# Gate logits of a GNN-FFN kernel as f32 products with tokens on the output partitions

**Profile.** How to read it: one execution, slowest core, us unless ns; L and a number is a source line. 1 busy time by engine, 2 the same in 40 slices (tenths; PEclk the granted TensorE clock), 3 DMA queues, 4 the chain that set the end, 5 groups by cost and what they waited for, 6 DMA issues and landing times.

```text
span 693.3 us, 14585 instructions
## 1 busy us (share of the span) xinstructions
PE 518.7 (75%) x5341; PEld 381.6 (55%) x5341; DVE 462.9 (67%) x1106; ACT 365.0 (53%) x625; POOL 354.9 (51%) x257
## 2 busy tenths in 40 slices
PE   2377987979797697979979995710499989698850
PEld 2245655646565464545535544510499989688850
DVE  7645757757576665786358767778679987787610
ACT  3954544635464464565255406540078978687730
POOL 1087888787878878700000000230257787878742
PEclk9989999999999999999999997755589999999985
DMA  8468788799978888725200034532169998834432
GB/s 198 151 172 221 207 203 214 199 203 205 218 212 204 210 200 211 186 81 203 102 0 1 1 121 135 195 110 101 29 206 265 280 269 240 247 71 72 67 41 34
DMA packets 75290, 108.89 MB, mean 157 GB/s; under 512 B 32139, under 2 KB 36803, under 8 KB 75246
## 3 DMA queue, kind: packets, MB, share of 16 engines
q0 software_dynamic: 43712, 53.95, 33.4%
q1 hardware_dynamic: 30364, 53.80, 26.1%
q10 hardware_dynamic: 1170, 0.55, 0.4%
HBM read 95.25 MB, written 12.79 MB: 156 GB/s over the span
## 4 chain that ended last, share of the span: by engine, by line
PE 27%; POOL 24%; DMA 18%; issue 14%; DVE 9%; ACT 6%; POOLq 0%; ACTq 0%; SPq 0%; DVEq 0%
PE bank L1250 13%; POOL pair L443 9%; DMA out<-rows_z,idx 8%; POOL big L443 7%; POOL out L462 5%; DMA pair<-node_rows,edge_home 4%; PE bank L1231 4%; DMA big<-node_rows,edge_home 4%; POOL big L453 3%; PE bank L1266 2%; PE bank L1216 2%; PE bank L1209 2%; DMA big<-token_rows,idx 2%; PE bank L1218 1%; ACT rows_z L528 1%
## 5 line engine op out<-in xcount | busy, mean ns | idle before, releaser
L1250 PE MATMUL bank<-big,pair 128*128 128x156 f16 (+2 forms) x1824 | 171.4, 254 | 12.9 <-DVE big L1115 6.4
L891 DVE SCALAR_TENSOR_TENSOR big<-bank,big 125x512 f16<-125x512 f32 x170 | 117.0, 689 | 80.0 <-ACT big L574 78.2
L574 ACT ACTIVATE big<-bank 125x512 f16<-125x512 f32 x170 | 101.5, 597 | 126.2 <-PE bank L1231 126.2
L1250 PEld LDWEIGHTS bank<-big,pair 128*128 128x128 f16 x1824 | 139.4, 100 | 40.7 <-DVE big L1115 8.7
L443 POOL DMA_INDIRECT big<-node_rows,edge_home x90 | 110.7, 1230 | 57.4 <-issue 55.6
L443 POOL DMA_INDIRECT pair<-node_rows,edge_home x80 | 97.0, 1213 | 24.4 <-issue 23.2
L473 POOL TENSOR_TENSOR big<-aggT,big 125x512 f16<-125x512 f32 x10 | 11.3, 1154 | 158.8 <-ACT big L636 158.8
L462 POOL DMA_INDIRECT out<-rows_z,idx x32 | 70.2, 2194 | 38.1 <-issue 20.3
L453 POOL DMA_INDIRECT big<-token_rows,idx x32 | 62.5, 1953 | 49.4 <-DVE idx L1104 40.9
L1209 PEld LDWEIGHTS bank<-edge_home,big 125*128 125x128 f16 x1400 | 66.3, 99 | 38.3 <-issue 6.3
L1231 PE MATMUL bank<-pair,ident_scaled 126*125 126x512 f16 x160 | 52.3, 410 | 27.4 <-DMA pair<-node_rows,edge_home 27.3
(11 more groups left out here) (207 smaller groups left out, 877.5 us busy)
## 6 DMA issues: line engine op xcount, KB each, us to landing
raw<-in_L_ffn_w SPq DMA_DIRECT2D x14, 1024.0 KB, 7.3
edge_home<-in_L_ffn_w SPq DMA_DIRECT2D x6, 1024.0 KB, 7.1
xs_home<-in_L_ffn_w SPq DMA_DIRECT2D x6, 1024.0 KB, 7.0
aggT<-in_L_ffn_w SPq DMA_DIRECT2D x6, 1024.0 KB, 7.7
pair<-in_edge_attr SPq DMA_DIRECT2D x36, 140.0 KB
raw<-in_L_gnn_W SPq DMA_DIRECT2D x16, 256.0 KB, 5.8
xs_home<-in_x SPq DMA_DIRECT2D x5, 448.0 KB
node_rows<-big SPq DMA_DIRECT2D x5, 448.0 KB
```

The lines of the kernel that those rows point to most:

```text
L574: act.activation(msg[:, b * J + j, 0, :], bank[j][0:P, :], ACT.Relu).then_inc(msg_hi, 1)
L891: dve.scalar_tensor_tensor(out=msg[:, b * J + j, 1, :], in0=bank[j][0:P, :], scalar=0.0, in1=msg[:, b * J + j, 0, :], op0=ALU.max, op1=ALU ...
L1250: last = pe.matmul(bk, weights(i, k), values(j, k), start=(begin and p == k == 0), stop=(end and p == 2 and k == n - 1), skip_group_check= ...
```

**Starting point.**

| | before |
|---|---|
| median of 3 runs | 710.45 us |
| the profiled execution's own time | 695.55 us |
| its span | 693.3 us |
| PE, DVE, ACT, POOL busy | 518.7, 462.9, 365.0, 354.9 us |
| mean granted TensorE clock | 0.905 |
| chain that ended last | PE 27%, POOL 24%, DMA 18%, issue 14%, DVE 9%, ACT 6% |

**Reference program.**

```python
x = x + gnn(x)                              # (1250, 512)
h = (x - mean(x)) / sqrt(var(x) + 1e-5)     # per row
logits = h @ gate_weight                    # (1250, 512) @ (512, 16)
affinity = softmax(logits, axis=-1)
# each expert takes the 156 tokens of highest affinity, runs
# gelu(rows @ w1 + b1) @ w2 + b2 on them and adds the result, weighted, to x
```

**Patch.** The f16 halves of the gate weights and of the turned rows go. ScalarE copies the turned tile to SBUF as f32; TensorE takes it as the stationary operand and moves the 16 f32 columns of the gate, so that the result has tokens on its partitions; VectorE reads the logits from PSUM. The ScalarE copies of the logits and the ten transposes go too, and the square root for the second five tiles stands ahead of the copy of tile 5.

```diff
-            act.wait_ge(gate_in, 16)
-            act.activation(gate16[:, :, 0, :], gate_s[:], ACT.Copy, scale=W_SCALE).then_inc(gate_hi, 1)
...
             for t in range(NT):
+                if t == NT // 2:
+                    deviations_2(1)
                 act.wait_ge(xt2_ps, t + 1)
-                act.activation(x16T[:, t, 0, :, :], bank[t % 3][:, 0:HK * P].rearrange("p (k n) -> p k n", k=HK),
-                               ACT.Copy).then_inc(xt2_hi, 1)
+                act.activation(xn2T[:, t, :, :], bank[t % 3][:, 0:HK * P].rearrange("p (k n) -> p k n", k=HK),
+                               ACT.Copy).then_inc(xt2_sb, 1)
                 if t < 4:
                     x16_high(t)
-                if t == 3:
-                    deviations_2(1)
-            for c in range(3):
-                logits_copy(c)
             load_table(ACT.Exp)
             act.wait_ge(lsub_ready, 1)
-            act.activation(lexp[:], lsub[:], ACT.Exp, scale=1.0 / W_SCALE).then_inc(exp_ready, 1)
+            act.activation(lexp[:], lsub[:], ACT.Exp).then_inc(exp_ready, 1)
...
-            dve.wait_ge(gate_hi, 1)
-            dve.scalar_tensor_tensor(out=gate16[:, :, 1, :], in0=gate_s[:], scalar=W_SCALE,
-                                     in1=gate16[:, :, 0, :], op0=ALU.mult, op1=ALU.subtract).then_inc(gate_lo, 1)
...
-            layernorm_stats(xs, mv2_ready, 1, between=first_lows)
-            x16T_low(3)
+            layernorm_stats(xs, mv2_ready, 1)
             layernorm_rows(xs, xn2, std2_ready, xn2_ready, 1)
-            for t in range(4, NT):
-                x16T_low(t)
             dve.wait_ge(logit_ps, 1)
-            parts = bank[7][0:P, 0:NT * 2 * EX].rearrange("p (t w e) -> p t w e", t=NT, w=2)
-            then(dve.tensor_copy(logits[:], parts[:, :, 1, :]))
-            then(dve.tensor_tensor(logits[:], parts[:, :, 0, :], logits[:], ALU.add))
-            then(dve.tensor_reduce(lmax[:], logits[:], AX.X, ALU.max))
+            logits = bank[7][0:P, 0:NT * EX].rearrange("p (t e) -> p t e", t=NT)
+            then(dve.tensor_reduce(lmax[:], logits, AX.X, ALU.max))
...
             def logit(t):
                 pe.wait_ge(xt2_sb, t + 1)
-                bk = bank[3 + t // 4][:, t % 4 * P:(t % 4 + 1) * P]
-                for k in range(HK):
-                    pe.matmul(bk[0:2 * EX, :], gate16[:, k, :, :].rearrange("p w e -> p (w e)"), x16T[:, t, 0, k, :],
-                              start=(k == 0), stop=False, skip_group_check=True)
                 for k in range(HK):
-                    last = pe.matmul(bk[0:EX, :], gate16[:, k, 0, :], x16T[:, t, 1, k, :],
-                                     start=False, stop=(k == HK - 1), skip_group_check=True)
-                if t % 4 == 3 or t == NT - 1:
-                    last.then_inc(logitT_ps, 1)
+                    last = pe.matmul(bank[7][0:P, t * EX:(t + 1) * EX], xn2T[:, t, k, :], gate_s[:, k, :],
+                                     start=(k == 0), stop=(k == HK - 1))
+                if t == NT - 1:
+                    last.then_inc(logit_ps, 1)
...
-            for t in range(NT):
-                pe.wait_ge(logitT_sb, t // 4 + 1)
-                last = pe.transpose(bank[7][0:P, t * 2 * EX:(t + 1) * 2 * EX], logitsT[:, t * P:(t + 1) * P],
-                                    ident[0:2 * EX, 0:2 * EX])
-            last.then_inc(logit_ps, 1)
```

More of the change, by code:

```diff
@@ L169, in gnn_ffn_kernel @@
         gate_s = sb("gate_s", [128, HK, EX], F32)
-        gate16 = sb("gate16", [128, HK, 2, EX], F16)
-        logits = sb("logits", [P, NT, EX], F32)
         lmax = sb("lmax", [P, NT], F32)
@@ L263, in gnn_ffn_kernel @@
         x16 = big[0:P, 0:NT * H].bitcast(F16).rearrange("p (t w h) -> p t w h", t=NT, w=2)
-        x16T = big[:, NT * H:NT * H + NT * HK * P].bitcast(F16).rearrange("p (t w k n) -> p t w k n", t=NT, w=2, n=P)
+        xn2T = big[:, NT * H:NT * H + NT * HK * P].rearrange("p (t k n) -> p t k n", t=NT, n=P)
         affT = z2T[:, 0, :]
         at_least = z2T[:, 1, :]
-        logitsT = rows_z2[0:2 * EX, 2 * N + NT * 128:3 * N + NT * 128]
-        assert 3 * N + NT * 128 <= NT * H
+        assert 2 * N + NT * 128 <= NT * H
         aff_lanes = rows_z2[0:P, 2 * N:2 * N + NT * 128].rearrange("p (t e l) -> p t e l", t=NT, e=EX)
@@ L297, in gnn_ffn_kernel @@
         mv2_ready = sem("mv2_ready"); std2_ready = sem("std2_ready"); xn2_ready = sem("xn2_ready")
-        rows_out = sem("rows_out"); x2_out = sem("x2_out"); xt2_ps = sem("xt2_ps"); xt2_hi = sem("xt2_hi"); xt2_sb = sem("xt2_sb"); logitT_ps = sem("logitT_ps"); logitT_sb = sem("logitT_sb")
+        rows_out = sem("rows_out"); x2_out = sem("x2_out"); xt2_ps = sem("xt2_ps"); xt2_sb = sem("xt2_sb")
         logit_ps = sem("logit_ps"); lsub_ready = sem("lsub_ready"); exp_ready = sem("exp_ready")
@@ L307, in gnn_ffn_kernel @@
         W1_hi = sem("W1_hi"); W1_lo = sem("W1_lo"); W2_hi = sem("W2_hi"); W2_lo = sem("W2_lo")
-        gate_hi = sem("gate_hi"); gate_lo = sem("gate_lo"); h_hi = sem("h_hi"); h_lo = sem("h_lo")
+        h_hi = sem("h_hi"); h_lo = sem("h_lo")
         h1_hi = sem("h1_hi"); h1_lo = sem("h1_lo"); e_hi = sem("e_hi"); e_lo = sem("e_lo")
@@ L1006, in _ @@
             layernorm_rows(xs, xn2, std2_ready, xn2_ready, 0)
[L1008 to L1015, removed]
             dve.wait_ge(x2_ready, NT)
-            layernorm_stats(xs, mv2_ready, 1, between=first_lows)
-            x16T_low(3)
+            layernorm_stats(xs, mv2_ready, 1)
             layernorm_rows(xs, xn2, std2_ready, xn2_ready, 1)
-            for t in range(4, NT):
-                x16T_low(t)
             dve.wait_ge(logit_ps, 1)
-            parts = bank[7][0:P, 0:NT * 2 * EX].rearrange("p (t w e) -> p t w e", t=NT, w=2)
-            then(dve.tensor_copy(logits[:], parts[:, :, 1, :]))
-            then(dve.tensor_tensor(logits[:], parts[:, :, 0, :], logits[:], ALU.add))
-            then(dve.tensor_reduce(lmax[:], logits[:], AX.X, ALU.max))
-            dve.tensor_tensor(lsub[:], logits[:], lmax[:].unsqueeze(2).to_broadcast([P, NT, EX]),
+            logits = bank[7][0:P, 0:NT * EX].rearrange("p (t e) -> p t e", t=NT)
+            then(dve.tensor_reduce(lmax[:], logits, AX.X, ALU.max))
+            dve.tensor_tensor(lsub[:], logits, lmax[:].unsqueeze(2).to_broadcast([P, NT, EX]),
                               ALU.subtract).then_inc(lsub_ready, 1)
@@ L1298, in _ @@
                 last.then_inc(y_ps, 1)
-            pe.wait_ge(gate_lo, 1)
+            pe.wait_ge(gate_in, 16)
             def logit(t):
                 pe.wait_ge(xt2_sb, t + 1)
-                bk = bank[3 + t // 4][:, t % 4 * P:(t % 4 + 1) * P]
                 for k in range(HK):
-                    pe.matmul(bk[0:2 * EX, :], gate16[:, k, :, :].rearrange("p w e -> p (w e)"), x16T[:, t, 0, k, :],
-                              start=(k == 0), stop=False, skip_group_check=True)
-                for k in range(HK):
-                    last = pe.matmul(bk[0:EX, :], gate16[:, k, 0, :], x16T[:, t, 1, k, :],
-                                     start=False, stop=(k == HK - 1), skip_group_check=True)
-                if t % 4 == 3 or t == NT - 1:
-                    last.then_inc(logitT_ps, 1)
+                    last = pe.matmul(bank[7][0:P, t * EX:(t + 1) * EX], xn2T[:, t, k, :], gate_s[:, k, :],
+                                     start=(k == 0), stop=(k == HK - 1))
+                if t == NT - 1:
+                    last.then_inc(logit_ps, 1)
             def row_transposes(t):
```

**Predicted.** VectorE's layer norm, then the TensorE, ScalarE and VectorE loop bound the path, with TensorE becoming pacer. The tail's 1.9 us less 0.5 to 2 us gave a likeliest gain of 1 us in 710.45: 709.5 us, range 700 to 716.

**After the run.** New time over old: 1.0141, so slower.

| | before | after |
|---|---|---|
| median of 12 runs | 708.49 us (695.55 to 714.97) | 714.33 us (705.92 to 721.91) |
| ratio of the runs, after to before | | 1.0141, interval [1.0078, 1.0204] |
| the profiled execution's own time | 695.55 us | 714.8 us |
| its span | 693.3 us | 712.8 us |
| mean granted TensorE clock | 0.905 | 0.866 |

What follows compares the result with a forecast made beforehand.

Steps and rivals of the forecast that it cites:

- TensorE becomes the pacer: Gate stage: a tile was to hold TensorE for 1.6 to 2.0 us against 1.15, mostly eating what VectorE saves.
- The tail saves 1.9 us, the ten transposes and two VectorE operations: After the last logits: transposes of 1.22 us and two VectorE operations of about 0.34 us each leave the path.
- Four f32 products cost 1.0 to 1.4 us a tile, and with the turning 1.6 to 2.0 us: TensorE per tile: four products at 0.24 to 0.36 us each replace eight f16 ones of 0.56 us; turning 0.59 us.
- TensorE finishes near 448 us, about where the old logits ended: End of the logits: five to six tiles of work left when the second rows begin to arrive, finishing near 448 us.
- The normalised rows of the second five tiles come 2 us sooner: VectorE between statistics and second rows: three or four of ten low halves (6.4 us in all) go, rows 2 us sooner.
- The other side: the clock stays low, logits near 460 us, 720 us in all: Gate stage at the lower clock: 3.2 to 4 us of TensorE a tile; chance 0.04 for slower by over 2%.

**Why the prediction was wrong.**

The main cause of the slowdown is TensorE's granted clock. The gate stage runs from the first normalised row to the row maxima of the softmax. With the tokens as stationary operand and 16 gate columns moving, TensorE was busy for 24.7 of the stage's 25.4 us and was granted 0.50 (1.2 GHz) all through, where in the kernel before the clock had come back to 1.00 (2.4 GHz) 8 us into the stage, with a mean of 0.98 over its last 10.7 us. The stage grew from 18.8 to 25.5 us. Kept at 1.00 by unread matmuls of 512 columns, 18 ahead of the stage and two after each tile's products, the same f32 products gave a stage of 17.9 us, even with 3.9 us of that extra work inside.

- *TensorE becomes the pacer.* Right: VectorE's busy time in the stage fell from 15.1 to 8.3 us, and TensorE filled it.
- *The tail saves 1.9 us, the ten transposes and two VectorE operations.* Right: the row maxima started 1.96 us after the last product before, and 0.02 us after it now.
- *Four f32 products cost 1.0 to 1.4 us a tile, and with the turning 1.6 to 2.0 us.* This step failed. Both prices were read where the granted clock was 1.00, and the stage did not have that clock. At 0.50 the products took 1.50 and the turning 0.91 us, 2.4 us a tile. At 1.00 they take 0.79 and 0.43 us, 1.2 us a tile: cheaper than the sum had it, since it was scaled from 0.36 us for one f32 product's two weight loads, and a product of this shape took 0.20 us.
- *TensorE finishes near 448 us, about where the old logits ended.* This rested on the clock coming back during the stage, as it had before at about 439 us. It never did. Less the 5.6 us by which the profiled execution was late already, the last product ended at 456.5 us, 8.6 us after the old one at 448.0; less the 1.9 us of the tail that is the 6.6 us of the stage.
- *The normalised rows of the second five tiles come 2 us sooner.* This failed too. Their statistics were ready 1.8 us sooner, counted from the first row, but the rows came 1.0 us later. The square root had been put behind the ScalarE copy of tile 4, which waits for TensorE. Behind the slow products this cost TensorE 0.18 us at most. With the gate stationary and f32 products it left TensorE idle for 0.62 us; with the gap ahead of the stage filled it cost nothing, as the square root started 0.03 us after its input was ready.
- *The other side: the clock stays low, logits near 460 us, 720 us in all.* This is what took place, at a smaller size, since a tile held TensorE for 2.4 us instead of 3.2 to 4 and the last product ended at 456.5 us instead of near 460. It was named as a rival and given little weight: a chance of 0.04 for a loss of over 2%. The loss that came is 1.4%. The median, 714.33 us, lies within the stated 700 to 716 us, but the forecast was a gain of 1 us and what came is a loss clear of the measurement.

Neither half of the change explains the loss alone. F32 products with the gate stationary, and the transposes back, took a stage of 20.1 us and the time of the kernel before (ratio 0.9995, interval 0.9946 to 1.0044): the clock reached 1.00 about 6 us into the stage. F16 halves with the tokens stationary took 19.9 us, at 0.50 for all but the first 1.8 us, and the whole kernel showed no measurable loss (ratio 0.9963, interval 0.9910 to 1.0015), because eight f16 products are short even there, 0.75 us a tile. The loss is the product of both: token-stationary products did not bring the clock back, and f32 makes them long, 1.50 us a tile.

That the array was idle before was the smaller part. With only the 4 us gap ahead of the stage filled by unread matmuls, the clock began at 1.00 and was at 0.50 again after 6 us; the stage still took 23.0 us. Each of these stages was read from one execution, the changed kernel's from two. Why the clock fell just when it did, once in unbroken work, stays open. Here a reader may set the Trainium skill beside the trace: its page "TensorE: Matmul & The Clock Gate", section "What's actually happening", says that the throttled state is the default and that activity releases it. The traces agree in part: the unread matmuls, two a tile, kept the clock at 1.00 for the whole stage of 17.9 us, but in the changed kernel 24.7 us of busy time of 25.4 us did not raise it from 0.50.

The same page, section "LDWEIGHTS (loading the stationary operand)", gives the nanoseconds of a load as its columns divided by 1.2. By that an estimate for 125 columns is 104 ns a load. At 1.00 the trace agrees, with 0.79 us for eight loads and their matmuls, or 99 ns each. At 0.50 the f32 trace doesn't: 1.55 us for eight is 194 ns each, and the measurement decides. Eight f16 loads of 125 columns and their matmuls took 0.82 us at the same 0.50, 103 ns each, so that the estimate fits there.

How much of the whole kernel's loss lies outside the stage is not settled. The two comparisons put the loss at 1.4% and 1.0% (10 and 7 us) with intervals that both hold the 6.6 us of the stage, and outside the stage the two profiled executions differ by 12.8 us, about as much as that of before lay under its own median.

**What to carry to other kernels.**

Which operand is stationary can decide a stage: all four forms of the products were recorded as eight loads and eight matmuls a tile, and their stages took 18.8 to 25.5 us. A swap of the operands can keep TensorE at its lower clock though it is busy throughout, and then everything else on TensorE in that stage, here the f32 turning, takes twice its time as well. Price a new TensorE stage at both levels: of the four forms, all with TensorE idle ahead of the stage, the two with the gate stationary got the upper level back after 8 and 6 us, and the two with the tokens stationary never did. When an engine is relieved, look also at what was interleaved to suit it: the moved square root cost 0.18 us at most behind the products at 0.50, and 0.62 us where the clock had come back.

**What the runs showed of the hardware.**

- Four f32 products with 125 stationary and 16 moving columns took 0.79 us at a granted clock of 1.00 and 1.55 us at 0.50, start to start; with 16 stationary and 125 moving they took 0.96 and 1.78 us. At equal clock the order with tokens stationary is the faster, by 18% at 1.00 and 13% at 0.50.
- Eight f16 products with 125 stationary columns, four with 32 and four with 16 moving, took 0.82 us at 0.50, start to start, about half of the 1.55 us of the four f32 ones, which are recorded as eight loads and eight matmuls too.
- The clock fell within the stage both shortly after work had run out (at 439.2 us with only the gap ahead of the stage filled by unread matmuls) and in the midst of unbroken work (at 445.3 us with one unread matmul of 512 columns a tile as well, 2 us after an idle 1.24 us that it had outlasted); with two a tile it stayed at 1.00 for 17.9 us, an idle 0.6 us included.
- The same f32 turning of a tile took 0.87 us at 0.50 and 0.43 us with two unread matmuls a tile at 1.00, start to start (0.91 us at 0.50 by the chain).
